# A recommendation model's first microseconds: a held weight load, two bias seeds by matmul, and a new order of the first roundings

## The chip, the cores and the metric

One core of one Trainium2 chip runs the kernel. The metric is the device time in microseconds (us). Before the change it is 90.64 us, the median of 3 runs (90.48 to 90.70).

## The reference, cut to what matters

2048 rows. Each row has a user embedding gathered from a table of 125,000 rows of 64, four small-table embeddings, and a visual vector of 256. A factorization-machine part and a three-layer network are added and a softmax over two values follows.

```python
user = user_emb[user_id]
hr = hour_emb[hour]
face = jnp.stack([gender_emb[gender], attr_emb[attribute], age_emb[age]], axis=1)
face = scale[:, None, :] * jnp.tanh(face)
embeddings = jnp.concatenate([user[:, None, :], hr[:, None, :], face], axis=1)
so = jnp.square(embeddings.sum(axis=1)) - jnp.square(embeddings).sum(axis=1)
fm = linear_part + 0.5 * so.sum(axis=1)[:, None]
vis = visual @ visu_w.T + visu_b
x = jnp.concatenate([embeddings.reshape(B, 5 * FACE_K), vis], axis=1)
x = jax.nn.relu(x @ w1.T + b1)
x = jax.nn.relu(x @ w2.T + b2)
x = x @ w3.T + b3
return jax.nn.softmax(fm + x, axis=1)
```

## The kernel before

The 2048 rows are worked in 8 groups of 256 rows, two tiles of 128 rows each. Every operand of the large matmuls is split into a rounded part (fp32r, made by ScalarE) and a rest (made by VectorE), and three matmuls make one product. The small tables are first multiplied with layer 1's weights (the "fold": four plain fp32 matmuls), so that a group's lookups become one matmul with a one-hot matrix. User rows come by GpSimd's indirect DMA, one per tile (`user_in[g]` counts those of a group), and TensorE transposes them. All large loads are issued in order by SyncE on one queue; GpSimd gathers tiles 0 to 3, waits for the last of the four chunks of `w2`, and gathers the rest. Before the real work TensorE runs matmuls on zeros (`keep_warm`). The bias of layer 2 is put into PSUM by ScalarE for tiles 2 to 15, ahead of their matmuls, and is added by VectorE afterwards for tiles 0 and 1.

Of the kernel before, what the change touches and what calls it, by code (L numbers as in the profile page):

```python
# [4 lines left out]
P = 128  # L5
# [25 lines left out]

ADDED_TILES = 2

def rec_program(nc, visual, user_ids, lookup_inputs, scale_cols, user_emb, fm_user, hidden1_w, fold_w,
                early_in_dram, visu_w, identity, bias1, lookup_tables, w2, out_rows, out):
    fp32 = mybir.dt.float32
# [8 lines left out]
    with ctx:  # L46
# [34 lines left out]
        w3_b = out_b[:, 1:3, :]  # L81
        warm = sb("warm", [P, HIDDEN], bf16)

        visw_both = sb("visw_both", [P, 2, P])
# [43 lines left out]
        base = sb("base", [P, TILES, 2])  # L128
        hidden2 = sb("hidden2", [P, ADDED_TILES, HIDDEN])
        dot_sink = sb("dot_sink", [P, 4, 2, HIDDEN])  # L130
# [32 lines left out]
        scale_c_in = sem("scale_c_in")  # L163
        user_in = [sem(f"user_in{g}") for g in range(GROUPS)]
        fm_rows_in = sem("fm_rows_in")
        out_done = sem("out_done")
# [15 lines left out]
        warm_zeroed = sem("warm_zeroed")  # L182
        bias_zeroed = sem("bias_zeroed")
        fold_marked = sem("fold_marked")
        fold_seeded = sem("fold_seeded")
# [67 lines left out]
        def first_part(n):  # L253

            return (ps_h[n][:, 0, :], slice(n, n + 1)) if n < 2 else (ps_fm[:], slice(2, 4))

        def last_half(half):

            return ps_l2[(3, 0)[half]][:, half * HALF:(half + 1) * HALF]
# [3 lines left out]
        @block.sync  # L263
        def _(sp):
            def group_in(g):
                sp.dma_start(vis_in[:, g], visual[:, g]).then_inc(visual_in[g], 16)
                sp.dma_start(lookup_in[:, g], lookup_inputs[:, g]).then_inc(lookups_in[g], 16)

            def w2_chunk(k):
                sp.dma_start(w2_raw[:, k, :], w2[:, k, :]).then_inc(w2_in[k], 16)  # L270

            sp.dma_start(ids[:], user_ids).then_inc(ids_in, 16)
            sp.dma_start(early[:], early_in_dram).then_inc(early_in, 16)
            sp.dma_start(fold_w_sb[:], fold_w).then_inc(fold_in, 16)
            sp.dma_start(visw_in[:], visu_w).then_inc(visw_in_done, 16)
            group_in(0)
            sp.dma_start(w1_raw[:], hidden1_w).then_inc(w1_in, 16)
            sp.dma_start(ident[:], identity).then_inc(ident_in, 16)
            sp.dma_start(vis_in[:, 1], visual[:, 1]).then_inc(visual_in[1], 16)
            w2_chunk(0)  # L280
            w2_chunk(1)
            w2_chunk(2)
            w2_chunk(3)
            sp.dma_start(lookup_in[:, 1], lookup_inputs[:, 1]).then_inc(lookups_in[1], 16)
            sp.dma_start(tab[:, 0:2 * EMB + 2], lookup_tables).then_inc(tab_in, 16)
            sp.dma_start(scale_c[:], scale_cols).then_inc(scale_c_in, 16)
            sp.dma_start(out_b[:], out_rows.rearrange("(a j) n -> a j n", a=1)
                         .to_broadcast([P, 3, HIDDEN])).then_inc(out_rows_in, 16)
            for g in range(2, GROUPS):
                group_in(g)  # L290
            sp.wait_ge(probs_done, 3)
            sp.dma_start(out, probs[:]).then_inc(out_done, 16)
            sp.wait_ge(out_done, 16)

        @block.gpsimd
        def _(pool):
            def gather_users(lo, hi):
                for t in range(lo, hi):
                    nc.gpsimd.indirect_dma_start(  # L299
                        out=user_rows[:, t, :], out_offset=None, in_=user_emb,  # L300
                        in_offset=bass.IndirectOffsetOnAxis(ap=emb_idx[:, t:t + 1], axis=0),
                    ).then_inc(user_in[t // TILES_PER_GROUP], 16)

            nc.gpsimd.memset(fold_bias[:], 0.0).then_inc(bias_zeroed, 1)
            pool.wait_ge(emb_idx_ready, 1)
            gather_users(0, 4)
# [9 lines left out]
            for g in range(GROUPS):  # L316
                pool.wait_ge(user_in[g], 16 * TILES_PER_GROUP)
            pool.wait_ge(fm_taken, GROUPS - 2)
# [26 lines left out]
        def _(act):  # L345
# [37 lines left out]
            def user_norms(g):  # L383

                act.wait_ge(user_in[g], 16 * TILES_PER_GROUP)
                for t in range(g * TILES_PER_GROUP, (g + 1) * TILES_PER_GROUP):
# [42 lines left out]
            act.wait_ge(bias_zeroed, 1)  # L429
            nc.scalar.dma_start(fold_bias[LOOKUP:LOOKUP + 1, :], bias1).then_inc(bias_in, 16)  # L430
            act.wait_ge(early_in, 16)
            nc.scalar.activation(fold_t[EMB:P, 0, :], fold_t[EMB:P, 0, :], ACT.Tanh)
            nc.scalar.activation(fold_t[:, 1, :], fold_t[:, 1, :], ACT.Tanh).then_inc(tables_tanh, 1)
            act.wait_ge(visw_in_done, 16)
            nc.scalar.activation(r(visw_hi), visw, ACT.Copy).then_inc(visw_hi_done, 1)
            fold_half_hi(0)
            visual_hi(0, 0)
            round_scale(0, 0)
            fold_half_hi(1)
            projection_rest(0)  # L440
            act.wait_ge(w1_in, 16)
            nc.scalar.activation(r(w1_hi[:]), w1_raw[:], ACT.Copy).then_inc(w1_hi_done, 1)
            inputs_hi(0, 0)
            visual_hi(1, 1)
            first_hi(0)
            w2_split(0)
# [6 lines left out]

            round_scale(1, 1)
            inputs_hi(1, 1)
# [54 lines left out]
        def _(dve):  # L510
# [66 lines left out]
            def output_dots(tile):  # L577

                dve.wait_ge(l2_ready, tile + 1)
                rows = ps_l2[tile % 4][:]  # L580
                if tile < ADDED_TILES:
                    link(nc.vector.tensor_tensor(out=hidden2[:, tile, :], in0=rows, in1=b2_b, op=ALU.add))
                    rows = hidden2[:, tile, :]
                for j in range(2):
# [15 lines left out]

            nc.vector.memset(warm[:], 0.0).then_inc(warm_zeroed, 1)
            dve.wait_ge(ids_in, 16)
            for n, (size, idx, ready) in enumerate(((USERS, emb_idx, emb_idx_ready), (VOCAB, fm_idx, fm_idx_ready))):
# [7 lines left out]
            for half in range(2):  # L611
# [5 lines left out]
                                    ALU.subtract).then_inc(visw_lo_done, 1)  # L617
            fold_half_lo(0)
            visual_lo(0, 0)
            merge_scale(0, 0)  # L620
            scaled_hot(0, 0)
            fold_half_lo(1)
            sum_projection(0)
# [11 lines left out]
            sum_projection(1)  # L635

            plain_hot(0, 0)
            make_hots(1, 1)
            inputs_lo(1, 1)
# [94 lines left out]
        def _(pe):  # L734
# [12 lines left out]
            def transpose_users(g):  # L747

                pe.wait_ge(user_in[g], 16 * TILES_PER_GROUP)
                pe.wait_ge(vis_rest_done, g + 1)  # L750
# [45 lines left out]
            def layer2(g, parity, t, users=None):  # L796
                tile = 2 * g + t
                if tile >= ADDED_TILES:
                    pe.wait_ge(l2_seeded, tile - ADDED_TILES + 1)
                o = ps_l2[tile % 4][:]  # L800
                tc = slice(t * P, (t + 1) * P)
                for k in range(KT):
                    if t == 0 and k % 2 == 0:
                        pe.wait_ge(h_lo_done, (g - 1) * 2 + k // 2 + 1)
                    hi = r(h_hi[:, parity, k, tc])
                    nc.tensor.matmul(o, hi, r(w2_hi[:, k, :]), start=(k == 0 and tile < ADDED_TILES), stop=False,  # L806
                                     skip_group_check=True)
                    nc.tensor.matmul(o, hi, r(w2_lo[:, k, :]), start=False, stop=False, skip_group_check=True)  # L808
# [6 lines left out]
            def first_layer2():  # L815

                for k in range(KT):
                    pe.wait_ge(first_lo_done, min(k, 2) + 1)
                    pe.wait_ge(w2_hi_done[k], 1)
                    for t in range(TILES_PER_GROUP):  # L820
                        tc = slice(t * P, (t + 1) * P)
                        nc.tensor.matmul(ps_l2[t][:], r(h_hi[:, 0, k, tc]), r(w2_hi[:, k, :]), start=(k == 0),
                                         stop=False)
                        nc.tensor.matmul(ps_l2[t][:], r(h_lo[:, 0, k, tc]), r(w2_hi[:, k, :]), start=False,
                                         stop=False)
                for k in range(KT):
                    pe.wait_ge(w2_lo_done[k], 1)
                    for t in range(TILES_PER_GROUP):
                        last = nc.tensor.matmul(ps_l2[t][:], r(h_hi[:, 0, k, t * P:(t + 1) * P]), r(w2_lo[:, k, :]),
                                                start=False, stop=(k == KT - 1))  # L830
                        if k == KT - 1:
# [4 lines left out]
            def last_layer2(half):  # L836
                pe.wait_ge(l2_seeded, TILES - ADDED_TILES + half)
                hc = slice(half * HALF, (half + 1) * HALF)
# [18 lines left out]
            keep_warm(1, ps_l2[2][:]).then_inc(fold_marked, 1)  # L857
            keep_warm(8, ps_l2[3][:])

# [3 lines left out]
            for half in range(2):  # L863
# [4 lines left out]
                last.then_inc(fold_done, 1)  # L868
            keep_warm(3, ps_l2[0][:])
            pe.wait_ge(visw_lo_done, 1)  # L870
            project(0, 0)
            keep_warm(2, ps_l2[0][:])

# [8 lines left out]
            transpose_users(0)  # L882
            keep_warm(2, ps_l2[0][:])
            pe.wait_ge(w1_lo_done, 1)
# [126 lines left out]
```

## Time and profile before

| what | us |
|---|---|
| time, median of 3 | 90.64 |
| the profiled execution's own time | 90.93 |
| its span in the profile | 88.8 |
| TensorE busy | 82.7 (93%) |
| VectorE busy | 66.5 (75%) |
| ScalarE busy | 48.6 (55%) |
| GpSimd busy | 37.7 (42%) |
| TensorE idle before its first matmul | 1.2 |
| the four later waits of TensorE that the waits view names | 0.3, 0.2, 0.2, 0.2 |
| from the start of the tail (last matmul over) to the end of the span | 3.8 |

```text
span 88.8 us, 1442 instructions
## 1 busy us (share of the span) xinstructions
PE 82.7 (93%) x469; PEld 67.8 (76%) x469; DVE 66.5 (75%) x181; ACT 48.6 (55%) x150; POOL 37.7 (42%) x45
## 2 busy tenths in 40 slices
PE   4999889999999999999999999999999999999910
PEld 1356568778869977997789888988898879888910
DVE  1716958999999999496749864985499969088981
ACT  1617469659792697375646654674477240980210
POOL 3575000877877877778777800000019502021110
PEclk9999999999999999999999999999999999999997
DMA  0999999999999979821011000000000000000000
GB/s 5 273 331 248 308 181 325 397 407 359 192 217 91 58 22 21 21 12 1 1 8 1 1 1 0 0 0 0 7 0 0 0 0 0 0 0 7 0 0 7
DMA packets 5288, 7.78 MB, mean 88 GB/s; under 512 B 1621, under 2 KB 2081, under 8 KB 5282
## 3 DMA queue, kind: packets, MB, share of 16 engines
q1 hardware_dynamic: 4256, 7.15, 23.3%
q0 software_dynamic: 1024, 0.54, 18.8%
q8 instruction: 4, 0.07, 0.3%
q14 instruction: 2, 0.02, 0.1%
q10 hardware_dynamic: 2, 0.00, 0.0%
HBM read 7.68 MB, written 0.02 MB: 87 GB/s over the span
## 4 chain that ended last, share of the span: by engine, by line
PE 67%; DMA 19%; SPq 6%; DVE 2%; issue 2%; POOL 1%; ACT 0%; ACTq 0%; DVEq 0%
PE ps_l L806 13%; PE ps_l L809 13%; PE ps_l L808 13%; DMA w_raw<-w 10%; DMA user_rows<-user_emb,emb_idx 9%; PE ps_h L760 4%; PE ps_h L761 3%; PE ps_h L767 3%; PE ps_h L771 3%; PE ps_h L768 3%; PE ps_xa L743 3%; PE ps_fm L793 2%; PE ps_xa L752 2%; PE ps_fm L792 1%; SPq L270 1%
## 5 line engine op out<-in xcount | busy, mean ns | idle before, releaser
L585 DVE SCALAR_TENSOR_TENSOR dot_sink<-ps_l,out_b 128x512 f32<-128x512 f32 x26 | 16.9, 688 | 9.3 <-PE ps_l L809 9.2
L299 POOL DMA_INDIRECT user_rows<-user_emb,emb_idx x16 | 16.1, 1008 | 13.6 <-DMA w_raw<-w 7.3
L806 PE MATMUL ps_l<-w_hi,h_hi 128*128 128x512 f32 x52 | 21.1, 406 | 0.1
L808 PE MATMUL ps_l<-w_lo,h_hi 128*128 128x512 f32 x52 | 20.5, 395 | 0.0
L809 PE MATMUL ps_l<-w_hi,h_lo 128*128 128x512 f32 x52 | 20.5, 395 | 0.0
L311 POOL DMA_INDIRECT fm_rows<-fm_user,fm_idx x16 | 15.3, 954 | 4.9 <-issue 4.9
L416 ACT ACTIVATE ps_l<-out_b 128x512 f32<-128x512 f32 x15 | 8.9, 596 | 7.2 <-DVE dot_sink L585 7.1
L809 PEld LDWEIGHTS ps_l<-w_hi,h_lo 128*128 128x128 f32 x52 | 9.8, 188 | 2.4
L806 PEld LDWEIGHTS ps_l<-w_hi,h_hi 128*128 128x128 f32 x52 | 9.8, 188 | 2.0 <-issue 0.2
L808 PEld LDWEIGHTS ps_l<-w_lo,h_hi 128*128 128x128 f32 x52 | 9.8, 188 | 1.8
L369 ACT ACTIVATE xa_hi<-ps_xa,visw_in 128x256 fp32r<-128x256 f32 x8 | 3.8, 476 | 11.1 <-PE ps_xa L752 9.0
L401 ACT ACTIVATE h_hi<-ps_h 128x512 fp32r<-128x512 f32 x14 | 8.0, 590 | 2.0 <-PE ps_h L771 2.0
L560 DVE SCALAR_TENSOR_TENSOR h_lo<-ps_h,h_hi 128x512 fp32r<-128x512 f32 x14 | 8.9, 677 | 0.2 <-ACT h_hi L401 0.2
L319 POOL TENSOR_TENSOR fm_total<-fm_sum,user_rows 128x768 f32<-128x768 f32 x1 | 1.9, 1924 | 15.2 <-DVE fm_sum L574 15.2
L760 PE MATMUL ps_h<-hot_scaled,fold_hi 128*128 128x256 f32 x28 | 8.2, 293 | 0.2 <-DVE xa_lo L554 0.2
L761 PE MATMUL ps_h<-hot_scaled,fold_lo 76*128 76x256 f32 x28 | 7.9, 283 | 0.0
L767 PE MATMUL ps_h<-xa_hi,w_hi 128*128 128x256 f32 x28 | 7.9, 283 | 0.0
L768 PE MATMUL ps_h<-xa_hi,w_lo 128*128 128x256 f32 x28 | 7.9, 280 | 0.0
L771 PE MATMUL ps_h<-xa_lo,w_hi 128*128 128x256 f32 x28 | 7.8, 280 | 0.0
L852 PE MATMUL ps_l<-warm 128*128 128x512 bf16 x16 | 6.1, 523 | 0.0
L760 PEld LDWEIGHTS ps_h<-hot_scaled,fold_hi 128*128 128x128 f32 x28 | 5.3, 188 | 0.6 <-DVE hot_scaled L532 0.6
L543 DVE TENSOR_TENSOR vis_lo<-vis_in,vis_hi 128x512 fp32r<-128x512 f32 x8 | 5.5, 688 | 0.2
(135 smaller groups left out, 174.8 us busy)
## 6 DMA issues: line engine op xcount, KB each, us to landing
vis_in<-visual SPq DMA_DIRECT2D x8, 256.0 KB, 7.3
lookup_in<-lookup_inputs SPq DMA_DIRECT2D x8, 256.0 KB, 8.4
w_raw<-w SPq DMA_DIRECT2D x4, 256.0 KB, 7.4
out_b<-out_rows SPq DMA_DIRECT2D x1, 768.0 KB, 8.1
fold_w_sb<-fold_w SPq DMA_DIRECT2D x1, 512.0 KB, 3.8
user_rows<-user_emb,emb_idx POOLq DMA_INDIRECT x16, 8.5
w_raw<-hidden_w SPq DMA_DIRECT2D x1, 256.0 KB, 5.8
fm_rows<-fm_user,fm_idx POOLq DMA_INDIRECT x16
```

The costliest lines, as they stand in the source:

```text
L299: nc.gpsimd.indirect_dma_start(out=user_rows[:, t, :], out_offset=None, in_=user_emb, in_offset=bass.IndirectOffsetOnAxis(ap=emb_idx[:, t: ...
L311: nc.gpsimd.indirect_dma_start(out=fm_rows[:, t, :], out_offset=None, in_=fm_user, in_offset=bass.IndirectOffsetOnAxis(ap=fm_idx[:, t:t + ...
L416: nc.scalar.activation(ps_l2[tile % 4][:], b2_b, ACT.Copy).then_inc(l2_seeded, 1)
L585: last = nc.vector.scalar_tensor_tensor(out=dot_sink[:, tile % 4, j, :], in0=rows, scalar=0.0, in1=w3_b[:, j, :], op0=ALU.max, op1=ALU.mul ...
L760: nc.tensor.matmul(o, r(fold_hi[:, mc]), r(hot_scaled[:, parity, :]), start=start, stop=False)
L761: nc.tensor.matmul(o, r(fold_lo[0:ROWS_A, mc]), r(hot_scaled[0:ROWS_A, parity, :]), start=False, stop=False)
L767: nc.tensor.matmul(o, r(w1_hi[:, mc]), r(xa_hi[:, parity, :]), start=False, stop=False)
L768: nc.tensor.matmul(o, r(w1_lo[:, mc]), r(xa_hi[:, parity, :]), start=False, stop=False)
L771: last = nc.tensor.matmul(ps_h[m // 2][:, m % 2, :], r(w1_hi[:, m * P:(m + 1) * P]), r(xa_lo[:, parity, :]), start=False, stop=stop)
L806: nc.tensor.matmul(o, hi, r(w2_hi[:, k, :]), start=(k == 0 and tile < ADDED_TILES), stop=False, skip_group_check=True)
L808: nc.tensor.matmul(o, hi, r(w2_lo[:, k, :]), start=False, stop=False, skip_group_check=True)
L809: last = nc.tensor.matmul(o, r(h_lo[:, parity, k, tc]), r(w2_hi[:, k, :]), start=False, stop=(k == KT - 1), skip_group_check=True)
```

## The change

- `w2`'s four chunks are issued by SyncE only once the gather of tile 0 has landed, and behind the second group's lookup rows. The gather of tile 0 gets a semaphore of its own, and the waits for group 0's users wait for both.
- Layer 2's bias for tiles 0 and 1 is put into PSUM by two plain fp32 matmuls (a matrix whose first row is ones, times a matrix whose first row is the bias) ahead of the fold. A second small load on ScalarE's queue brings the bias; GpSimd and VectorE clear and fill the two operands. Of the ten matmuls on zeros ahead of the fold six remain. VectorE's two later additions are gone.
- ScalarE and VectorE work the first group's visual rows and scales ahead of the fold's roundings, and ScalarE rounds the second group's scales ahead of the first hidden rows.

```diff
-ADDED_TILES = 2
+FIRST_TILES = 2
...
 def rec_program(nc, visual, user_ids, lookup_inputs, scale_cols, user_emb, fm_user, hidden1_w, fold_w,
-                early_in_dram, visu_w, identity, bias1, lookup_tables, w2, out_rows, out):
+                early_in_dram, visu_w, identity, bias1, bias2, lookup_tables, w2, out_rows, out):
     fp32 = mybir.dt.float32
...
         warm = sb("warm", [P, HIDDEN], bf16)
+        seed_bias = sb("seed_bias", [P, HIDDEN])
+        seed_ones = sb("seed_ones", [P, P])
...
         base = sb("base", [P, TILES, 2])
-        hidden2 = sb("hidden2", [P, ADDED_TILES, HIDDEN])
         dot_sink = sb("dot_sink", [P, 4, 2, HIDDEN])
...
         user_in = [sem(f"user_in{g}") for g in range(GROUPS)]
+        first_users_in = sem("first_users_in")
         fm_rows_in = sem("fm_rows_in")
...
         bias_zeroed = sem("bias_zeroed")
+        seed_bias_in = sem("seed_bias_in")
+        ones_ready = sem("ones_ready")
         fold_marked = sem("fold_marked")
...
+        def users_landed(engine, g):
+
+            if g == 0:
+                engine.wait_ge(first_users_in, 16)
+                engine.wait_ge(user_in[0], 16)
+            else:
+                engine.wait_ge(user_in[g], 16 * TILES_PER_GROUP)
+
         def last_half(half):
...
             sp.dma_start(vis_in[:, 1], visual[:, 1]).then_inc(visual_in[1], 16)
+            sp.dma_start(lookup_in[:, 1], lookup_inputs[:, 1]).then_inc(lookups_in[1], 16)
+            sp.wait_ge(first_users_in, 16)
             w2_chunk(0)
...
             w2_chunk(3)
-            sp.dma_start(lookup_in[:, 1], lookup_inputs[:, 1]).then_inc(lookups_in[1], 16)
             sp.dma_start(tab[:, 0:2 * EMB + 2], lookup_tables).then_inc(tab_in, 16)
...
                         in_offset=bass.IndirectOffsetOnAxis(ap=emb_idx[:, t:t + 1], axis=0),
-                    ).then_inc(user_in[t // TILES_PER_GROUP], 16)
+                    ).then_inc(first_users_in if t == 0 else user_in[t // TILES_PER_GROUP], 16)
             nc.gpsimd.memset(fold_bias[:], 0.0).then_inc(bias_zeroed, 1)
+            nc.gpsimd.memset(seed_bias[:], 0.0).then_inc(bias_zeroed, 1)
             pool.wait_ge(emb_idx_ready, 1)
...
             for g in range(GROUPS):
-                pool.wait_ge(user_in[g], 16 * TILES_PER_GROUP)
+                users_landed(pool, g)
             pool.wait_ge(fm_taken, GROUPS - 2)
...
-                act.wait_ge(user_in[g], 16 * TILES_PER_GROUP)
+                users_landed(act, g)
                 for t in range(g * TILES_PER_GROUP, (g + 1) * TILES_PER_GROUP):
...
             nc.scalar.dma_start(fold_bias[LOOKUP:LOOKUP + 1, :], bias1).then_inc(bias_in, 16)
+            act.wait_ge(bias_zeroed, 2)
+            nc.scalar.dma_start(seed_bias[0:1, :], bias2).then_inc(seed_bias_in, 16)
             act.wait_ge(early_in, 16)
...
             nc.scalar.activation(r(visw_hi), visw, ACT.Copy).then_inc(visw_hi_done, 1)
-            fold_half_hi(0)
             visual_hi(0, 0)
             round_scale(0, 0)
+            fold_half_hi(0)
             fold_half_hi(1)
...
             visual_hi(1, 1)
+            round_scale(1, 1)
             first_hi(0)
...
-            round_scale(1, 1)
             inputs_hi(1, 1)
...
                 rows = ps_l2[tile % 4][:]
-                if tile < ADDED_TILES:
-                    link(nc.vector.tensor_tensor(out=hidden2[:, tile, :], in0=rows, in1=b2_b, op=ALU.add))
-                    rows = hidden2[:, tile, :]
                 for j in range(2):
...
             nc.vector.memset(warm[:], 0.0).then_inc(warm_zeroed, 1)
+            link(nc.vector.memset(seed_ones[:], 0.0))
+            nc.vector.memset(seed_ones[0:1, :], 1.0).then_inc(ones_ready, 1)
             dve.wait_ge(ids_in, 16)
...
                                     ALU.subtract).then_inc(visw_lo_done, 1)
-            fold_half_lo(0)
             visual_lo(0, 0)
...
             scaled_hot(0, 0)
+            fold_half_lo(0)
             fold_half_lo(1)
...
+            make_hots(1, 1)
             plain_hot(0, 0)
-            make_hots(1, 1)
             inputs_lo(1, 1)
...
-                pe.wait_ge(user_in[g], 16 * TILES_PER_GROUP)
+                users_landed(pe, g)
                 pe.wait_ge(vis_rest_done, g + 1)
...
                 tile = 2 * g + t
-                if tile >= ADDED_TILES:
-                    pe.wait_ge(l2_seeded, tile - ADDED_TILES + 1)
+                if tile >= FIRST_TILES:
+                    pe.wait_ge(l2_seeded, tile - FIRST_TILES + 1)
                 o = ps_l2[tile % 4][:]
...
                     hi = r(h_hi[:, parity, k, tc])
-                    nc.tensor.matmul(o, hi, r(w2_hi[:, k, :]), start=(k == 0 and tile < ADDED_TILES), stop=False,
-                                     skip_group_check=True)
+                    nc.tensor.matmul(o, hi, r(w2_hi[:, k, :]), start=False, stop=False, skip_group_check=True)
                     nc.tensor.matmul(o, hi, r(w2_lo[:, k, :]), start=False, stop=False, skip_group_check=True)
...
                         tc = slice(t * P, (t + 1) * P)
-                        nc.tensor.matmul(ps_l2[t][:], r(h_hi[:, 0, k, tc]), r(w2_hi[:, k, :]), start=(k == 0),
-                                         stop=False)
+                        nc.tensor.matmul(ps_l2[t][:], r(h_hi[:, 0, k, tc]), r(w2_hi[:, k, :]), start=False,
+                                         stop=False, skip_group_check=True)
                         nc.tensor.matmul(ps_l2[t][:], r(h_lo[:, 0, k, tc]), r(w2_hi[:, k, :]), start=False,
-                                         stop=False)
+                                         stop=False, skip_group_check=True)
                 for k in range(KT):
...
                         last = nc.tensor.matmul(ps_l2[t][:], r(h_hi[:, 0, k, t * P:(t + 1) * P]), r(w2_lo[:, k, :]),
-                                                start=False, stop=(k == KT - 1))
+                                                start=False, stop=(k == KT - 1), skip_group_check=True)
                         if k == KT - 1:
...
             def last_layer2(half):
-                pe.wait_ge(l2_seeded, TILES - ADDED_TILES + half)
+                pe.wait_ge(l2_seeded, TILES - FIRST_TILES + half)
                 hc = slice(half * HALF, (half + 1) * HALF)
...
             keep_warm(1, ps_l2[2][:]).then_inc(fold_marked, 1)
-            keep_warm(8, ps_l2[3][:])
+            keep_warm(3, ps_l2[3][:])
+
+            pe.wait_ge(ones_ready, 1)
+            pe.wait_ge(seed_bias_in, 16)
+            for t in range(FIRST_TILES):
+                nc.tensor.matmul(ps_l2[t][:], seed_ones[:], seed_bias[:], start=True, stop=True)
+            keep_warm(1, ps_l2[3][:])
...
                 last.then_inc(fold_done, 1)
-            keep_warm(3, ps_l2[0][:])
+            keep_warm(3, ps_l2[3][:])
             pe.wait_ge(visw_lo_done, 1)
             project(0, 0)
-            keep_warm(2, ps_l2[0][:])
+            keep_warm(2, ps_l2[3][:])
...
             transpose_users(0)
-            keep_warm(2, ps_l2[0][:])
+            keep_warm(2, ps_l2[3][:])
             pe.wait_ge(w1_lo_done, 1)
...
         "bias1": np.asarray(L0_rec_b1)[None, :],
+        "bias2": np.asarray(L0_rec_b2)[None, :],
         "lookup_tables": lookup_tables,
...
         "out_rows": np.concatenate([np.asarray(L0_rec_b2)[None, :], L0_rec_w3]),
```

## Rows read from the trace of the kernel before

**Rows 1.** Timeline, 0 to 22 us: the bias load's issue; TensorE up to the first transposes.

```profile
1.29 0.51 ACTq L430 DMA_DIRECT2D fold_bias<-bias  x1
...
1.59 4.05 PE L852 MATMUL ps_l<-warm 128*128 128x512 bf16 x9
5.58 1.31 PE L866 MATMUL ps_fm<-fold_w_sb,early 128*128 128x256 f32 x4
6.73 1.03 PE L866 MATMUL ps_l<-fold_w_sb,early 128*128 128x256 f32 x4
...
11.09 0.38 PE L752 MATMUL ps_xa<-ident,user_rows 128*64 128x128 f32 x2 [0.30 <-issue]
```

**Rows 2.** Chain that ended last: start us, us, what; 6 to 25.5 us.

```profile
6.39 8.80 DMA w_raw<-w
...
16.70 8.29 DMA user_rows<-user_emb,emb_idx
...
25.04 0.41 PE ps_xa L752 x2
```

## The prediction

> TensorE bounds the kernel: it is busy for 82.7 of 88.8 us, and behind its first matmul and ahead of the tail it waits for less than 1 us in all. So little can be won, and what delays its first stage or its third group's user rows is paid in full.
>
> First stage. The change drops four of the matmuls on zeros and adds two plain fp32 matmuls of 512 columns. On zeros nine took 3.99 us, 0.44 each, so 1.8 us go away. The fold's two pairs of 256 columns took 1.15 and 0.86 us, so a plain matmul of 512 columns costs 0.86 us at the later pace; the pace rises only during the fold, and ahead of it I take up to twice that [rows 1]. The bias is issued near 1.8 us and lands, I estimate, near 4.0, behind a short gap on TensorE. Two seeds, part slow and part fast, end near 6.7, and the fold ends near 8.6 instead of 7.6. About 0.4 us of this comes back, because the one-hot rows are made ahead of the fold's roundings, and 0.3 us because TensorE waits now for the first users at 11.09 [rows 1]. Left: 0.1 to 0.3 us late.
>
> Gathers. The third group's transposes at 25.04 hang on w2's last chunk (landed 15.19) and a gather of 8.29 us behind it [rows 2]. Held until about 8.7 us, w2 has an emptier queue but a later start: 14 to 16 us, so from 0.2 us gained (the wait there) to 0.8 us lost.
>
> Sum: 90.64 + 0.2 from the first stage and 0.05 from the gathers gives 90.9 us. VectorE's two additions are off the path.
>
> The strongest way to the other side: users land a microsecond earlier, the bias arrives in time and the seeds merely replace idle work, so that the transposes start near 10.6 and w2 lands by 14, which gives 90.1 us. In the worse case TensorE's pace rises later than it did, and that costs another 0.8 us.
>
> I predict 90.9 us, range 90.1 to 91.8; chances: faster 0.30, within 0.3% 0.25, slower 0.45.

## The result and the profile after

The changed kernel takes 92.00 us (median of 4 runs, 91.80 to 92.27), the kernel before, run beside it, 90.67 us (4 runs, 90.48 to 91.15). The ratio is 1.014, with a 95% interval from 1.0093 to 1.0187: slower by 1.3 us. The profiled execution took 92.27 us, with a span of 90.2 us, 1.4 us more than before. Every ratio here compares fast runs alone, while a time is the median of all runs of a kernel, of which some fell in a slower state.

The three waits of TensorE after the change that matter here (engine, line, what it waited for: us in total, times, longest):

```profile
PE ps_xa L767 <- DMA user_rows<-user_emb,emb_idx: 0.5, 1, 0.5
PE ps_l L836 <- ACT w_hi L439: 0.5, 1, 0.5
PE ps_l L877 <- DMA seed_bias<-bias: 0.4, 1, 0.4
```

The timeline of TensorE after the change up to the third group's transposes; L877 are the seeds, L886 the fold, L897 the first one-hot matmul, L767 the transposes of user rows, L836 the begin of layer 2:

```profile
3.89 3.51 PE L877 MATMUL ps_l<-seed_bias,seed_ones 128*128 128x512 f32 x4 [0.39 <-DMA seed_bias<-bias]
...
7.46 1.03 PE L886 MATMUL ps_fm<-fold_w_sb,early 128*128 128x256 f32 x4
8.32 1.03 PE L886 MATMUL ps_l<-fold_w_sb,early 128*128 128x256 f32 x4
...
10.56 0.47 PE L897 MATMUL ps_h<-hot_scaled,fold_hi 128*128 128x256 f32 x1
...
12.40 0.38 PE L767 MATMUL ps_xa<-ident,user_rows 128*64 128x128 f32 x2 [0.53 <-DMA user_rows<-user_emb,emb_idx]
...
16.05 0.47 PE L836 MATMUL ps_l<-w_hi,h_hi 128*128 128x512 f32 x1 [0.49 <-ACT w_hi L439]
...
26.35 0.38 PE L767 MATMUL ps_xa<-ident,user_rows 128*64 128x128 f32 x2
```

Against [rows 1] the fold begins at 7.46 instead of 5.58, but the first transposes come only 1.31 us later (12.40 against 11.09), and TensorE stands 0.53 us for the user rows ahead of them. Layer 2 begins at 16.05; in the kernel before it began at 14.02:

```profile
13.57 0.39 PE L743 MATMUL ps_xa<-vis_hi,visw_both 128*128 128x256 f32 x2
...
14.02 0.47 PE L822 MATMUL ps_l<-w_hi,h_hi 128*128 128x512 f32 x1
```

That is 2.03 us, and 0.72 us of it is given back by the third transposes (26.35 against 25.04). Of this, 0.35 us comes right ahead of them, where the kernel before stands for the third group's users, and 0.29 us at the begin of the second group's layer 2, where the kernel before takes 0.40 us from one matmul to the next and the changed one 0.11. From there on neither trace names a wait of TensorE, so the 1.31 us reach the end.

The chain of waits after the change, 0 to 34 us (start, us, what):

```profile
3.33 5.83 DMA user_rows<-user_emb,emb_idx
9.18 6.08 DMA w_raw<-w
15.28 0.64 ACT w_hi L439
15.92 0.14 issue
16.05 0.47 PE ps_l L836
```

The chain (the one that ended last, up to this point) no longer passes through the gather of the third group, as it did in [rows 2]. It is: first gather, then w2's first chunk, then its rounding, then layer 2. GpSimd starts its fifth gather, which waits for w2's last chunk, at 17.66 instead of 15.45:

```profile
17.66 0.94 POOL L312 DMA_INDIRECT user_rows<-user_emb,emb_idx  x1 [9.38 <-DMA w_raw<-w]
```

### The profile page after: what moved, and what is told of

The parts are those of the page before. It is cut to its first block, busy times and chain, and to the rows that moved or that the text cites. A ratio compares the mean times of both kernels' runs of the same rounds, so it can differ in the third digit from the quotient of the medians.

```text
span 90.2 us, 1448 instructions
## 1 busy us (share of the span) xinstructions
PE 83.2 (92%) x469; PEld 68.3 (76%) x469; DVE 65.7 (73%) x181; ACT 48.7 (54%) x150; POOL 38.6 (43%) x46
## 4 chain that ended last, share of the span: by engine, by line
PE 78%; DMA 15%; DVE 2%; ACT 1%; issue 1%; ACTq 0%; DVEq 0%
PE ps_l L821 14%; PE ps_l L822 13%; PE ps_l L823 13%; DMA w_raw<-w 7%; DMA user_rows<-user_emb,emb_idx 6%; PE ps_h L775 4%; PE ps_h L776 4%; PE ps_h L782 4%; PE ps_h L786 4%; PE ps_h L783 4%; PE ps_xa L758 3%; PE ps_l L836 2%; PE ps_l L843 2%; PE ps_l L838 2%; PE ps_fm L808 2%; DMA ids<-user_ids 2%
## 5 line engine op out<-in xcount | busy, mean ns | idle before, releaser
L598 DVE SCALAR_TENSOR_TENSOR dot_sink<-ps_l,out_b 128x512 f32<-128x512 f32 x30 | 19.4, 687 | 9.2 <-PE ps_l L823 9.1
L325 POOL DMA_INDIRECT fm_rows<-fm_user,fm_idx x16 | 15.9, 996 | 4.9 <-issue 4.9
L370 ACT ACTIVATE vis_hi<-vis_in 128x512 fp32r<-128x512 f32 x8 | 5.0, 625 | 1.8 <-DMA vis_in<-visual 1.8
```

The costliest lines, as they stand in the source:

```text
L325: nc.gpsimd.indirect_dma_start(out=fm_rows[:, t, :], out_offset=None, in_=fm_user, in_offset=bass.IndirectOffsetOnAxis(ap=fm_idx[:, t:t + ...
L598: last = nc.vector.scalar_tensor_tensor(out=dot_sink[:, tile % 4, j, :], in0=rows, scalar=0.0, in1=w3_b[:, j, :], op0=ALU.max, op1=ALU.mul ...
```

## The experiments

The load part has two halves: the second group's lookup rows (256 KB) go ahead of w2, and w2 (the matrix of layer 2, 1 MB in four chunks) waits for the first gather. The table has all kernels; "fifth gather" is the start of GpSimd's first gather behind w2, "layer 2" and "third users" are starts on TensorE, all from one profile each. The kernels called "alone" are the changed kernel with its other parts taken back; what is left of those (a semaphore of its own for the first gather, another PSUM bank for some matmuls on zeros) is also in the kernel with the wait alone, which took no longer than the kernel before.

| kernel | lookup rows ahead of w2 | w2 waits | fifth gather | layer 2 | third users | ratio to before (95%) |
|---|---|---|---|---|---|---|
| before | no | no | 15.45 | 14.02 | 25.04 | 1 |
| seeds alone | no | no | 16.07 | 14.45 | 24.77 | 1.0034 (0.9996 to 1.0072) |
| wait alone | no | yes | 15.76 | 14.26 | 24.94 | 1.0018 (0.9989 to 1.0047) |
| seeds and first group's order | no | no | 15.94 | 15.01 | 25.27 | 1.0061 (1.0026 to 1.0096) |
| changed, loads as before | no | no | 15.17 | 18.29 | 29.81 | 1.0474 (1.0434 to 1.0515) |
| lookup rows ahead, alone | yes | no | 18.07 | 16.16 | 26.83 | 1.0143 (1.0080 to 1.0207) |
| load part alone (both halves) | yes | yes | 17.31 | 15.72 | 26.40 | 1.0156 (1.0060 to 1.0252) |
| changed, without the wait | yes | no | 17.73 | 14.86 | 26.05 | 1.0200 (1.0128 to 1.0272) |
| changed, without seeds | yes | yes | 17.59 | 15.94 | 26.60 | 1.0156 (1.0122 to 1.0189) |
| changed, old order | yes | yes | 18.00 | 16.48 | 26.84 | 1.0139 (1.0091 to 1.0186) |
| changed | yes | yes | 17.66 | 16.05 | 26.35 | 1.0140 (1.0093 to 1.0187) |

**Changed, loads as before.**

```diff
-            sp.dma_start(lookup_in[:, 1], lookup_inputs[:, 1]).then_inc(lookups_in[1], 16)
-            sp.wait_ge(first_users_in, 16)
             w2_chunk(0)
...
             w2_chunk(3)
+            sp.dma_start(lookup_in[:, 1], lookup_inputs[:, 1]).then_inc(lookups_in[1], 16)
```

> The changed kernel with w2's loads put back where they were (no wait for the first gather, ahead of the second group's lookup rows); seeds by matmul and new order stay. Theory H (the hold is the main cause: w2's first chunk landed at 15.3 us and TensorE stood for it until 16.05, where it had begun layer 2 at 14.02): TensorE reaches layer 2 near 14.8, and the kernel takes 90.8 to 91.1 us, 0.9 us or more below the 92.0 of the changed one. Theory S (the seeds are the main cause: the first one-hot matmul came 1.0 us later): the first one-hot matmul still starts near 10.6, and the kernel stays within 0.4 us of the changed one, 91.6 to 92.0.

It took 95.73 us, which neither theory had, H (the wait costs the time) or S (the seeds cost it). The timelines of ScalarE and TensorE in it:

```profile
16.85 0.51 ACT L364 ACTIVATE scale_signed<-lookup_in,early 128x256 fp32r<-128x256 f32 x1 [4.07 <-DMA lookup_in<-lookup_inputs]
...
17.53 0.62 ACT L438 ACTIVATE w_hi<-w_raw 128x512 fp32r<-128x512 f32 x1
```

```profile
18.29 0.47 PE L835 MATMUL ps_l<-w_hi,h_hi 128*128 128x512 f32 x1 [3.77 <-ACT w_hi L438]
...
20.36 0.63 PE L835 MATMUL ps_l<-w_hi,h_hi 128*128 128x512 f32 x1
20.78 0.63 PE L837 MATMUL ps_l<-w_hi,h_lo 128*128 128x512 f32 x1
```

The new order puts the second group's scale rounding ahead of the first hidden rows and of w2's roundings on ScalarE. With the lookup rows behind w2, ScalarE stood 4.07 us for them, and everything in its queue behind it stood too. So the parts of the change hang together: the early rounding needs the early load. After 3.77 us of standing TensorE also ran slower, 0.43 us from one matmul of 512 columns to the next instead of 0.23; the windows view (stretch: us, busy time of the engines, granted clock, DMA share, GB/s) has its granted clock at 0.71 there, a mean between full speed and half of it:

```profile
14.00:20.30 6.30, 2.54 (x11) 2.00 (x10) 2.27 (x5) 3.45 (x8) 4.22 (x4) 0.90 1.03 340
20.30:24.00 3.70, 3.70 (x13) 2.91 (x12) 3.51 (x8) 0.54 (x2) 2.79 (x3) 0.71 1.07 223
```

This run says nothing against the loads as the cause. Its fifth gather started at 15.17, the earliest of all.

**Changed, without seeds.** The eight matmuls on zeros and VectorE's additions are put back, the two seed matmuls and their operands taken out.

```diff
-            keep_warm(3, ps_l2[3][:])
...
-            for t in range(FIRST_TILES):
-                nc.tensor.matmul(ps_l2[t][:], seed_ones[:], seed_bias[:], start=True, stop=True)
-            keep_warm(1, ps_l2[3][:])
+            keep_warm(8, ps_l2[3][:])
```

> The changed kernel with eight matmuls on zeros ahead of the fold again and tiles 0 and 1 given their bias by VectorE, as before; the hold and the new order stay. Theory H: the one-hot matmuls start near 9.5 again, but TensorE then stands for the first users (near 12.3) and for w2 (near 15.3), and the kernel takes 91.6 to 92.0 us. Theory S: 90.6 to 91.0 us.

92.29 us. The time did not come back, although the fold began at 5.19 instead of 7.46. TensorE then stood at other places:

```profile
PE ps_l L835 <- ACT w_hi L439: 0.7, 1, 0.7
PE ps_xa L757 <- ACT vis_hi L370: 0.6, 1, 0.6
PE ps_xa L766 <- DMA user_rows<-user_emb,emb_idx: 0.5, 1, 0.5
PE ps_h L890 <- DVE fold_lo L607: 0.4, 1, 0.4
```

The seeds are not the cause of the 1.3 us: without them TensorE stands for the user rows and for w2 instead.

**Changed, old order** of ScalarE's and VectorE's first roundings.

```diff
+            fold_half_hi(0)
             visual_hi(0, 0)
             round_scale(0, 0)
-            fold_half_hi(0)
             fold_half_hi(1)
...
             visual_hi(1, 1)
-            round_scale(1, 1)
             first_hi(0)
```

> The changed kernel with ScalarE and VectorE in their old order (fold roundings first, second group's scales and one-hot rows where they were); the hold and the seeds stay. Both theories put little on the order: within 0.3 us of the changed kernel, 91.8 to 92.3 us. If the order itself cost the time, because ScalarE stood 1.8 us for the first visual rows, it would take 91.3 us or less.

92.28 us: the order is not the cause either. In this one profile the first users came late as well, and TensorE stood 1.63 us for them.

**Changed, without the wait.**

```diff
             sp.dma_start(lookup_in[:, 1], lookup_inputs[:, 1]).then_inc(lookups_in[1], 16)
-            sp.wait_ge(first_users_in, 16)
             w2_chunk(0)
```

> The changed kernel with SyncE's wait for the first gather taken out and nothing else: the second group's lookup rows stay ahead of w2, seeds and new order stay. Theory H (the wait itself costs the time, through later landings of w2 and of the first users): w2's last chunk lands near 15.9 us instead of 17.4, TensorE does not stand for w2 or for the first users, layer 2 begins near 14.5, and the kernel takes 90.8 to 91.3 us. Theory S (the seeds): it stays at 91.7 to 92.1 us.

92.23 us. My theory, that the wait itself cost the time, fell here. w2's first chunks came in time (layer 2 at 14.86), but ScalarE stood 0.79 us for the third and TensorE 0.60 us behind it, and the third group's users hung on the fourth:

```profile
17.56 0.48 PE L835 MATMUL ps_l<-w_hi,h_hi 128*128 128x512 f32 x1 [0.60 <-ACT w_hi L438]
...
26.05 0.41 PE L766 MATMUL ps_xa<-ident,user_rows 128*64 128x128 f32 x2 [0.18 <-DMA user_rows<-user_emb,emb_idx]
```

**Load part alone**, in the kernel before.

```diff
+            sp.dma_start(lookup_in[:, 1], lookup_inputs[:, 1]).then_inc(lookups_in[1], 16)
+            sp.wait_ge(first_users_in, 16)
             w2_chunk(0)
...
             w2_chunk(3)
-            sp.dma_start(lookup_in[:, 1], lookup_inputs[:, 1]).then_inc(lookups_in[1], 16)
```

> The kernel before with only the load part of the change: the second group's lookup rows ahead of w2, and w2 held until the first gather has landed; bias by VectorE, old order. Theory H: TensorE stands for the first users and for w2, layer 2 begins near 16.0 us instead of 14.02, and the kernel takes 91.6 to 92.3 us. Theory S: 90.5 to 91.0 us.

92.53 us, ratio 1.0156: the loads alone cost the whole difference. TensorE stood 0.95 us for the first users and 0.66 us for w2's first chunk:

```profile
11.92 0.38 PE L766 MATMUL ps_xa<-ident,user_rows 128*64 128x128 f32 x2 [0.95 <-DMA user_rows<-user_emb,emb_idx]
...
15.72 0.47 PE L835 MATMUL ps_l<-w_hi,h_hi 128*128 128x512 f32 x1 [0.66 <-ACT w_hi L439]
```

**Seeds alone**, in the kernel before: only the bias by matmul.

> The kernel before with only the seeds by matmul: loads and orders as before. Theory H: the fold ends 0.6 to 1.6 us later, part of it comes back in the waits that TensorE had before, and the kernel takes 90.8 to 91.3 us. Theory S: 91.7 to 92.1 us.

90.91 us against 90.72 (10 and 13 runs), ratio 1.0034 with an interval that holds 1. The two seeds took about 3.1 us, at the low pace of that stretch, and the fold still began at 6.72:

```profile
3.60 3.06 PE L876 MATMUL ps_l<-seed_bias,seed_ones 128*128 128x512 f32 x4
...
6.72 1.03 PE L885 MATMUL ps_fm<-fold_w_sb,early 128*128 128x256 f32 x4
```

What was left open was which half of the load part counts. Two more kernels tell them apart, and a third settles the rest of the change.

**Lookup rows ahead, alone**, in the kernel before.

```diff
+            sp.dma_start(lookup_in[:, 1], lookup_inputs[:, 1]).then_inc(lookups_in[1], 16)
             w2_chunk(0)
...
             w2_chunk(3)
-            sp.dma_start(lookup_in[:, 1], lookup_inputs[:, 1]).then_inc(lookups_in[1], 16)
```

> The kernel before with one row moved: the second group's lookup rows are issued ahead of w2, without any wait. Theory Q (256 KB more ahead of w2 is what counts: everything behind it lands later, and GpSimd's gathers hang on w2's last chunk): 91.3 to 92.2 us, with the third group's transposes near 26 us instead of 25.04. Theory W (the wait counts, and the late w2 in the run without it was chance or came from the rest of the change): 90.5 to 91.0 us.

92.54 us, ratio 1.0143, without any wait. Its chain of waits has w2's first chunk in flight for 9.79 us, and GpSimd's fifth gather starts at 18.07:

```profile
5.58 9.79 DMA w_raw<-w
15.39 0.63 ACT w_hi L438
```

```profile
18.07 1.37 POOL L312 DMA_INDIRECT user_rows<-user_emb,emb_idx  x1 [9.83 <-DMA w_raw<-w]
```

```profile
16.16 0.47 PE L834 MATMUL ps_l<-w_hi,h_hi 128*128 128x512 f32 x1 [0.81 <-ACT w_hi L438]
```

In this profile ScalarE also stood 1.6 us for the first group's lookup rows, and TensorE 1.5 us behind it; but it then waited 0.81 us more for w2, so w2 set the begin of layer 2. The two traces also differ in what had moved when w2's last chunk landed, 0.26 us ahead of the fifth gather. The windows view up to that time, for the kernel before and for this one (a row holds the stretch, its length, the busy time of the engines, granted clock, DMA share and GB/s):

```profile
0.00:15.19 15.19, 13.47 (x60) 8.35 (x61) 8.35 (x22) 8.14 (x18) 4.68 (x9) 1.00 0.87 234
```

```profile
0.00:17.80 17.80, 13.82 (x62) 8.55 (x63) 8.90 (x23) 8.68 (x18) 4.69 (x9) 1.00 0.88 243
```

That makes an estimated 3.55 MB and 4.33 MB: 0.8 MB more, of which the lookup rows are only 0.26. The number of user gathers ahead of that time is the same, so most of the rest belongs to loads issued behind w2.

**Wait alone**, in the kernel before, with the lookup rows still behind w2.

```diff
+            sp.wait_ge(first_users_in, 16)
             w2_chunk(0)
```

> The kernel before with w2 held until the first gather has landed, and the second group's lookup rows still behind it. Theory W: TensorE stands for the first users and for w2, layer 2 begins near 15.7 us, and the kernel takes 91.7 to 92.5 us. Theory Q: w2 lands little later than in the kernel before, 90.6 to 91.2 us.

90.95 us against 90.80 (10 and 20 runs), ratio 1.0018: a difference that cannot be told from none. w2's first chunk is issued 3.6 us later than before, at 8.57, and still arrives at 13.46 (8.57 + 4.89), nearly in time; the first users don't keep TensorE waiting:

```profile
3.29 5.27 DMA user_rows<-user_emb,emb_idx
8.57 4.89 DMA w_raw<-w
```

```profile
10.68 0.38 PE L766 MATMUL ps_xa<-ident,user_rows 128*64 128x128 f32 x2
...
14.26 0.47 PE L835 MATMUL ps_l<-w_hi,h_hi 128*128 128x512 f32 x1 [0.42 <-ACT w_hi L439]
```

**Seeds and the first group's order**, loads as before, the second group's scale rounding in its old place.

> The changed kernel with the loads as before and, so that ScalarE doesn't stand for the second group's lookup rows, their scale rounding and one-hot rows in their old place; the seeds and the first group's new order stay. If the load part is the whole cause, 90.6 to 91.2 us; if seeds and order together cost as much, 91.7 us or more.

91.33 us, ratio 1.0061 (1.0026 to 1.0096): seeds and order together cost 0.6% (about half a microsecond) when w2 is in time. VectorE's fold rests come last, and TensorE stood 0.45 us for them ahead of the first one-hot matmul:

```profile
10.98 0.36 PE L896 MATMUL ps_h<-hot_scaled,fold_hi 128*128 128x256 f32 x1 [0.45 <-DVE fold_lo L605]
```

## Why the prediction was wrong

The prediction was 90.9 us with a range of 90.1 to 91.8; 92.0 us was measured. The direction was right, slower, but for another reason than the one that was summed up (0.2 us for the seeds, 0.05 us for w2 and the gathers behind it), so that much was luck. The size was missed by 1.1 us, and with it the range.

- **The main cause of the 1.3 us is that the second group's lookup rows, 256 KB, were moved ahead of w2 (layer 2's weights, 1 MB in four chunks) on the same queue.** This move alone, in the kernel before, gave a ratio of 1.0143 (1.0080 to 1.0207); the whole change gave 1.0140. With the loads back in their old order, and the second group's scale rounding back with them, the changed kernel was at 1.0061. Across eleven profiles the gather that waits for w2's last chunk started between 15.17 and 16.07 us in the five kernels with these rows behind w2, and between 17.31 and 18.07 us in the six with them ahead. In five of these six TensorE begins layer 2 near 16 us instead of 14.0, because w2's first chunk is not there; in the sixth, without the wait, it stands 0.60 us inside layer 2 for the third chunk. From the third group on it has no gap in which the time could come back.
- **The step that failed** is the one on w2's landing, put at 0.05 us in the sum and between 0.2 us gained and 0.8 us lost in its bounds. The prediction spoke only of the hold, SyncE's wait for the first gather ("an emptier queue but a later start: 14 to 16 us"), and never priced the 256 KB that the diff puts ahead of w2, though it was one of its lines. w2's last chunk landed near 17.4 us, and the two load moves alone, in the kernel before, gave a ratio of 1.0156 (1.0060 to 1.0252), about 1.4 us. The hold itself was priced rightly as near to nothing: with only the wait added the kernel took 90.95 us against 90.80, ratio 1.0018.
- **The wrong consumer.** The prediction let a late w2 act through the third group's gather. In the changed kernel TensorE waited for w2 itself, 0.49 us, at the begin of layer 2 (in the kernel before w2's first chunk had landed by 13.25 us, when ScalarE could round it without a wait), and at the third group it didn't wait at all.
- **"Users land a microsecond earlier"**, the strongest way to the other side, did not happen: TensorE's first transposes stood 0.53 us for the user rows and came at 12.40 instead of 11.09. With the wait alone they came at 10.68 without standing; with the lookup rows ahead and the wait they stood 0.95 us and came at 11.92. The first gather took 5.27 us with the wait alone and 5.69 to 6.14 us in the four kernels that have both, so the bytes ahead of w2 seem to have stood in the way of the first gathers too; one profile of each is all there is for it. The prediction also counted 0.3 us as TensorE's wait for these users in the kernel before; its row puts that wait down to "issue", a wait for nothing that the profile shows.
- **The seeds** were priced nearly right in what reaches the end, too low on the spot. These are the two matmuls that put the bias in. The fold behind them was expected to end at 8.6 us and ended near 9.2, as the two took 3.5 us, wholly at the low pace, instead of about 2.7. Yet with the seeds alone the kernel took 90.91 us against 90.72, an interval that holds no change; expected were 0.1 to 0.3 us. In the changed kernel they cost nothing that shows: without them it took 92.29 us, since TensorE then waited for users and w2.
- **The new order** of ScalarE's and VectorE's first roundings was expected to give back 0.4 us. It showed no gain: with the old order the changed kernel took 92.28 us, and seeds and the first group's order together, with the loads and the second group's rounding as before, cost 0.61% (0.26 to 0.96).
- **What the parts need of each other** was not seen at all. With the change's order but the old loads the kernel took 95.73 us, as ScalarE stood 4.07 us for the second group's lookup rows before it could round w2, and TensorE's granted clock was 0.71 in the stretch from 20.3 to 24.0 us, behind a stand of 3.8 us. The early rounding of the second group's scales needs the early load, and the early load is what costs.

The Trainium skill says in "DMA: Bandwidth & Descriptors", section "Queues, rings and completion order", that each DMA engine consumes a ring's descriptors in ring order, while completions need not come in the order of issue. The traces agree with the first part in that what stands ahead in the queue is paid by what stands behind it. How much, only the runs tell: in the two kernels that hold w2, with the lookup rows behind and ahead, w2's first chunk is issued at 8.57 and 9.14 us (the first gather lands 0.57 later) and takes 4.89 and 5.78 us (0.89 more), 1.46 us together.

What stays open is the rest. 256 KB at the 289 GB/s which the kernel before moved from 9.5 to 12.5 us is an estimated 0.9 us, and that fits the longer flight of w2's first chunk. The last chunk is later by more, 1.5 us with the wait (17.31 against 15.76 for the gather behind it) and 2.6 us without (18.07 against 15.45). In the kernels with the wait the first gather's 0.57 us is part of it. Without the wait an estimated 0.8 MB more had moved in all by the time w2's last chunk landed (4.33 MB against 3.55), at nearly the same rate (243 and 234 GB/s), and 0.8 MB at 289 GB/s would be an estimated 2.7 us. So loads issued behind w2 took a larger share ahead of its end; why they did is not shown.

## What to carry to other kernels

Before judging a wait or a reordered load, list what stands ahead of the critical transfer on its queue and price every byte; a transfer of 256 KB moved ahead of the weights cost more than a wait of 3.6 us on the same weights. When a rounding is moved ahead in an engine's program, look at which load it drags ahead with it, and whether something nearer the critical path must make room. An ablation that takes back only one of two coupled moves (here the load but not the rounding) makes a new stall and tells nothing of the part: take both back, or add each part alone.

## What the runs showed of the hardware that I had not expected

- Holding 1 MB of weights back by 3.6 us left only 100 GB/s moving for 3 us, against 289, and cost nothing that could be told. The DMA share still reads 0.79 in that stretch, so it doesn't show that little moved. The windows view of the kernel with the wait alone, and of the kernel before (the last two numbers are DMA share and GB/s):

```profile
9.50:12.50 3.00, 2.77 (x19) 2.18 (x19) 2.39 (x6) 1.75 (x4) 0.00 (x0) 1.00 0.79 100
12.50:15.50 3.00, 2.58 (x18) 2.18 (x16) 1.82 (x5) 2.40 (x6) 0.00 (x0) 1.00 1.08 401
```

```profile
9.50:12.50 3.00, 2.47 (x16) 1.77 (x16) 1.95 (x4) 1.68 (x4) 0.00 (x0) 1.00 1.17 289
12.50:15.50 3.00, 3.00 (x22) 2.74 (x22) 2.43 (x5) 2.53 (x6) 0.05 (x1) 1.00 0.90 266
```

  The held weights flow at 401 GB/s afterwards, and in the kernel before the stream sags to 266 GB/s in that stretch, so both have w2 at nearly the same time (its last chunk at 15.5 and 15.2 us).
- Two plain fp32 matmuls of 512 columns took 3.51 us in the changed kernel and 3.06 us in the one with the seeds alone, in the first microseconds, against 0.86 us for two of 256 columns behind them. The granted clock reads 1.00 there all the same (3.6 to 7.4 us, both kernels), so the low pace shows only in the distance between matmuls.
